# Another order for the opening of an expert phase: up products, gate transposes, roundings and weight splits

**Profile.** How to read it: one execution, slowest core, us unless ns; L and a number is a source line. 1 busy time by engine, 2 the same in 40 slices (tenths; PEclk the granted TensorE clock), 3 DMA queues, 4 the chain that set the end, 5 groups by cost and what they waited for, 6 DMA issues and landing times.

```text
span 143.0 us, 2399 instructions; the slowest of 8 cores (142.5 to 143.0 us)
## 1 busy us (share of the span) xinstructions
PE 132.4 (93%) x901; PEld 117.0 (82%) x901; DVE 85.4 (60%) x202; ACT 71.0 (50%) x125; POOL 29.8 (21%) x35
## 2 busy tenths in 40 slices
PE   6999999988599989999999999999999999999920
PEld 6878878866488889888999899989998999899920
DVE  3034489296789897654577432869654545445491
ACT  5044798796953453666735534443535344444100
POOL 8100046981999300000000000004000000000040
PEclk9999999999999999999999999998999999999995
DMA  4899999200599991000000469970400000000004
GB/s 94 233 290 296 323 345 323 104 5 9 124 290 181 257 274 53 0 0 5 0 0 9 140 250 265 293 229 1 149 5 0 0 0 0 0 7 0 0 0 147
DMA packets 6363, 16.80 MB, mean 117 GB/s; under 512 B 816, under 2 KB 1840, under 8 KB 6352
## 3 DMA queue, kind: packets, MB, share of 16 engines
q1 hardware_dynamic: 6352, 16.65, 40.2%
HBM read 15.53 MB, written 1.11 MB: 116 GB/s over the span
## 4 chain that ended last, share of the span: by engine, by line
PE 76%; DVE 12%; DMA 6%; issue 2%; ACT 1%; DVEq 0%; ACTq 0%
PE up_ps L760 26%; PE m L778 17%; PE acc L778 13%; DMA gates<-gate_dram 4%; PE up_ps L567 3%; DVE h_lo L1051 3%; DVE h_gelu L1060 3%; PE up_ps L573 2%; PE acc L682 2%; PE acc L674 1%; PE m L730 1%; PE m L703 1%; DMA gate_dram<-gate_t 1%; PE m L586 1%; DVE ln_stats L922 1%
## 5 line engine op out<-in xcount | busy, mean ns | idle before, releaser
L1051 DVE TENSOR_TENSOR h_lo<-h_gelu,h_hi 128x512 fp32r<-128x512 f32 x36 | 26.8, 749 | 22.0 <-ACT h_hi L477 21.9
L477 ACT ACTIVATE h_hi<-h_gelu 128x512 fp32r<-128x512 f32 x36 | 22.6, 630 | 24.2 <-DVE h_gelu L1060 16.7
L466 ACT ACTIVATE h_gelu<-up_ps 128x512 f32<-128x512 f32 x36 | 21.2, 593 | 24.0 <-PE up_ps L760 19.7
L1060 DVE TENSOR_TENSOR h_gelu<-h_gelu,gates 128x512 f32<-128x512 f32 x32 | 24.6, 771 | 14.2 <-ACT h_gelu L466 13.7
L760 PE MATMUL up_ps<-x1t_hi,up_hi 128*128 128x512 f32 x72 | 28.8, 400 | 0.0
L760 PE MATMUL up_ps<-x1t_hi,up_lo 128*128 128x512 f32 x72 | 28.5, 396 | 0.0
L357 POOL TENSOR_TENSOR ln_rstd<-ln_var_eps,mhalf 128x2 f32<-128x2 f32 (+1 forms) x9 | 6.6, 758 | 104.0 <-DVE ln_var_eps L932 104.0
L778 PE MATMUL acc<-dn_hi,h_hi 128*128 128x256 f32 x72 | 20.6, 286 | 2.3 <-DVE h_lo L1051 2.3
L760 PE MATMUL up_ps<-x1t_lo,up_hi 128*128 128x512 f32 x72 | 22.4, 392 | 0.0
L778 PE MATMUL m<-dn_hi,h_lo 128*128 128x256 f32 x72 | 20.5, 284 | 0.0
L778 PE MATMUL m<-dn_lo,h_hi 128*128 128x256 f32 x72 | 20.5, 284 | 0.0
(11 more groups left out here) (143 smaller groups left out, 168.6 us busy)
## 6 DMA issues: line engine op xcount, KB each, us to landing
gates<-gate_dram SPq DMA_DIRECT2D x16, 512.0 KB, 7.9
gates<-up_t SPq DMA_DIRECT2D x5, 384.0 KB, 12.3
gates<-down_t SPq DMA_DIRECT2D x5, 384.0 KB, 12.7
x_t<-xt SPq DMA_DIRECT2D x4, 256.0 KB, 6.3
x_tok<-xt_prefix SPq DMA_DIRECT2D x2, 512.0 KB, 7.1
out<-out_tok SPq DMA_DIRECT2D x3, 256.0 KB, 2.7
h_gelu<-up_t SPq DMA_DIRECT2D x1, 384.0 KB, 9.2
h_gelu<-down_t SPq DMA_DIRECT2D x1, 384.0 KB, 9.6
```

The source lines that it names most:

```text
L466: act.activation(h_gelu[:, (NE * t + u) % NHG, :], up_ps[u % NUP][:, :], ACT.Gelu).then_inc(gelu_done, 1)
L477: act.activation(h_hi[:, u % RING, :], h_gelu[:, g % NHG, :], ACT.Copy).then_inc(hi_done, 1)
L1051: dve.tensor_tensor(h_lo[:, u % RING, :], h_gelu[:, (NE * t + u) % NHG, :], h_hi[:, u % RING, :].bitcast(F32), ALU.subtract).then_inc(lo_d ...
L1060: dve.tensor_tensor(held, held, gates[:, r, :], ALU.mult)\
```

**Old kernel.**

| | before |
|---|---|
| time, median of 3 (lowest to highest) | 144.6 us (144.47 to 144.82) |
| the profiled execution: time / span of its slowest core | 144.74 us / 143.0 us |
| TensorE (PE) matmul busy | 132.4 us, 93% |
| VectorE (DVE) busy | 85.4 us, 60% |
| ScalarE (ACT) busy | 71.0 us, 50% |
| GpSimd (POOL) busy | 29.8 us, 21% |
| chain that ended last | PE 76%, DVE 12%, DMA 6%, issue 2% |

**Task.**

```python
x = _layernorm(x + attention(x))           # 4 sequences of 2048 tokens, 256 wide
up_s = jnp.einsum('th,seh->tse', xt, shared_up)             # 2 shared experts, 128 wide
shared = jnp.einsum('tse,she->th', gelu(up_s), shared_down)
probs = softmax(xt @ router_w.T)                             # 16 routed experts
topk_p, topk_i = top_k(probs, 4)
gate = zeros_like(probs).at[arange(T)[:, None], topk_i].add(topk_p)
up_r = jnp.einsum('th,reh->tre', xt, routed_up)
act = gelu(up_r) * gate[:, :, None]
routed = jnp.einsum('tre,rhe->th', act, routed_down)
x = _layernorm(x + shared + routed)
```

**Change tried.** TensorE makes the up product of expert 3 ahead of the gate transposes of the first tile, and that of expert 5 ahead of the first two down products. ScalarE rounds weight parts in the order (1,1), (2,0), (2,1) around the router's copy and exponential, makes the roundings of the first two experts directly behind their Gelus, and copies the transposed gates after the third Gelu. The low parts of weight parts (1,0) and (4,1) go from GpSimd to VectorE, which makes (1,0) ahead of the router and its first two expert low parts ahead of the second half of the moments. GpSimd has two rounds of four parts, where it had six and then four.

```diff
-        BY_DVE = ((2, 1), (3, 1))
+        BY_DVE = ((1, 0), (2, 1), (3, 1), (4, 1))
...
-            for c, k in parts[:6]:
+            for c, k in parts[:4]:
                 split_low(c, k)
             for a, b in PAIRS:
                 rstd(ln1, 1, a, b)
-            for c, k in parts[6:]:
+            for c, k in parts[4:]:
                 split_low(c, k)
...
             split(1, 0)
             front_o(1, 1)
+            split(1, 1)
             front_lgt(0)
-            split(1, 1)
             split(2, 0)
+            split(2, 1)
             front_exp(0)
...
             gelu(0, 0)
             gelu(0, 1)
-            split(2, 1)
+            high(0, 0)
+            high(0, 1)
+            gelu(0, 2)
             front_gate(0)
-            gelu(0, 2)
             split(3, 0)
+            gelu(0, 3)
             split(3, 1)
-            high(0, 0)
-            gelu(0, 3)
-            high(0, 1)
             split(4, 0)
             gelu(0, 4)
...
                 up(0, 1)
                 up(0, 2)
+                up(0, 3)
                 front_gatet(0)
-                for u in range(3, 5):
-                    up(0, u)
+                up(0, 4)
+                up(0, 5)
                 down(0, 0)
                 down(0, 1)
-                for u in range(5, 8):
-                    up(0, u)
+                up(0, 6)
+                up(0, 7)
                 front_x1t(1, range(NCH))
...
             front_o(1, 1)
+            split_low(1, 0)
             router_shift(0)
             front_moments(1, 0)
             router_gate(0)
-            front_moments(1, 1)
-            split_low(*BY_DVE[0])
             low(0, 0)
             low(0, 1)
+            front_moments(1, 1)
+            split_low(2, 1)
             for i in range(2):
                 front_x1(1, i)
-            split_low(*BY_DVE[1])
+            split_low(3, 1)
+            split_low(4, 1)
             gate(0, 2)
```

**Estimate beforehand.** The prediction took TensorE to bound the kernel once the experts run; filled waits (1.04 + 1.66 us) and a shorter gates chain (2.5 us) agreed on about 2.5 us saved, giving 142.2 us, range 141.4 to 143.8.

**Effect.** New time over old: 0.9876, so faster.

The changed kernel takes 143.34 us (median of 4, 143.02 to 143.52) against 144.71 us (144.47 to 145.35): a ratio of 0.9876, 95% interval 0.9834 to 0.9917. That is 1.4 us faster, inside the range forecast, where 2.4 us were expected. The profiled execution took 143.37 us, its slowest core (core 2) a span of 141.6 us.

A forecast was written before the change was run, and what follows sets the result against it.

The forecast's parts named there:

- The two TensorE waits of 1.04 and 1.66 us are filled: Opening, before the gate transposes and first down products: reordered up products fill both waits; tenth up product ends about 2.7 us earlier.
- The gates land 0.35 us later and VectorE begins its products then; it has room for its two extra parts meanwhile: Opening: gates land near 42.4 instead of 42.04 us, the transfer still costing 6.40 us; VectorE fits two extra parts while waiting.
- GpSimd ends near 44 us, so only one gate product is stretched: Behind the gates: GpSimd, with eight parts instead of ten, ends near 44 us; one gate product costs 2 us, later operations about 0.7 each.
- The third low part is ready 2.5 us earlier: End of the chain through the gates: VectorE's third low part is ready near 45.8 instead of 48.26 us.
- Both sides, TensorE's idle times and the chain through the gates, give about 2.5 us: Opening: TensorE's filled waits (1.04 + 1.66 us) and the earlier low part (2.5 us) were said to agree on the gain.
- The later stages keep the gain: After the opening: later stages are dense TensorE work, so the gain of about 2.5 us stays to the end.
- A slower end, if the new VectorE part ahead of the router is stretched and delays the gates: Ahead of the router's maximum: VectorE's new part, stretched beside GpSimd, delays the gates; kernel takes 145.4 us; chance of slower 0.08.

**Why the prediction was right in direction and too large.**

The main cause of the gain is the assignment of the weights' low parts, above all that of weight part (4,1), the down part of the fifth chunk, to VectorE. Before, all three VectorE operations between the landing of the gates and the third low part (two gate products and the subtraction) ran beside GpSimd's weight parts and took 6.2 us on the profiled core, up to 2.34 us each. Now GpSimd ends 2.0 us earlier and the third takes 0.68 us. Positions are counted from the start of the first tile's logits transposes, and the opening ends where the eleventh up product starts: at +29.41 us before and +28.00 after. With the new orders kept and parts (1,0) and (4,1) given back to GpSimd it ended at +29.33 on the one core that kept the full clock, so the assignment is worth 1.33 of the 1.41 us there; with the old orders kept and the assignment changed alone it ended at +28.28, worth 1.13. With part (4,1) alone given back it ended at +28.90 on three cores at the full clock and later on two at a lower one, so that part is worth 0.90 us or more on these five; on the other three cores, where the gates landed earlier, it is worth 0.25. The other 0.43 us go with the early round of six parts, which kept the layer norm's power waiting on GpSimd; no run isolated it.

GpSimd's lines around that power (`ln_rstd`), behind which its last round begins, on core 7 before:

```profile
35.27 1.82 POOL L351 TENSOR_TENSOR up_lo<-gates,up_hi 128x768 fp32r<-128x768 f32 x1 [3.59 <-ACT up_hi L379]
37.05 1.79 POOL L357 TENSOR_TENSOR ln_rstd<-ln_var_eps,mhalf 128x2 f32<-128x2 f32 x2
38.81 1.86 POOL L351 TENSOR_TENSOR up_lo<-gates,up_hi 128x768 fp32r<-128x768 f32 x1
```

and on core 2 after:

```profile
35.69 1.27 POOL L357 TENSOR_TENSOR ln_rstd<-ln_var_eps,mhalf 128x2 f32<-128x2 f32 x1 [3.91 <-DVE ln_var_eps L933]
36.92 6.88 POOL L351 TENSOR_TENSOR up_lo<-gates,up_hi 128x768 fp32r<-128x768 f32 x3
```

Point by point:

- *The two TensorE waits of 1.04 and 1.66 us are filled.* Right; neither is there after, and the tenth up product began 3.1 us earlier, at +16.6 instead of +19.7, where 2.7 were forecast. But that alone is worth nothing: with TensorE's old order put back in the changed kernel the first wait returned, 1.15 us, the later one of 1.36 us went, and the opening ended at +28.01 instead of +28.00. TensorE works in order, and time gained ahead of the third down product is given back there, as its low part is not ready.
- *The gates land 0.35 us later and VectorE begins its products then; it has room for its two extra parts meanwhile.* The gate transposes began 0.15 us later (+5.50 instead of +5.35). The first product did begin at 42.04 us (+14.27, against +14.0 to +14.7 before), but not because of the gates: VectorE was busy with weight part (4,1), 2.59 us beside GpSimd, until that moment, and on the profiled core the gates cost no wait. The room was there on five cores: with part (4,1) given back to GpSimd VectorE waited 1.96 to 2.80 us for the gates on them, and 0.26 to 1.53 us on the other three.
- *GpSimd ends near 44 us, so only one gate product is stretched.* This step failed. GpSimd ended at 46.05 us (45.7 counted as on the core of the forecast), and both gate products were stretched, 4.56 us for two, where 2 and 0.7 were forecast. The forecast took two parts off GpSimd's end, at 1.8 us or more each. But the last round has four parts before and after (8.9 and 9.1 us); it only begins 2.3 us earlier, at +9.15 instead of +11.41, behind the layer norm's power. That power waited for the sixth early part before and waits for VectorE's variance now: 3.91 us of idle time on GpSimd, in which one part less in the early round buys nothing. Part (1,0) lies there; giving it back ended the opening 0.16 us earlier. The new order of VectorE, with its first two low parts ahead of that variance, has a share in the wait: with the assignment changed alone GpSimd ended at +17.76 instead of +18.28, and one gate product alone was stretched. And the extra part that VectorE took beside GpSimd stretched a part of GpSimd, to 2.54 us, where it took 1.83 with part (4,1) given back and VectorE waiting.
- *The third low part is ready 2.5 us earlier.* Mis-sized: it came 1.42 us earlier, and so did the end of the opening. Where GpSimd's last two parts were left out, the low part came another 2.6 to 3.1 us earlier, the three stalls ahead of down products went on five of eight cores, and the kernel took 141.59 us: the mechanism was right, and two of the three stretched operations are still in the changed kernel.
- *Both sides, TensorE's idle times and the chain through the gates, give about 2.5 us.* The sum of TensorE's idle times is no estimate of a gain as long as the low part is late; that it agreed with the other number was chance.
- *The later stages keep the gain.* Right: from the eleventh up product to the end of the span, core 2 takes 85.8 us before and 85.9 us after.
- *A slower end, if the new VectorE part ahead of the router is stretched and delays the gates.* It did not come: part (1,0) took 0.98 us there, VectorE still waited 0.84 us for the logits behind it, and the router began at +0.50 as before.

The orders are not quite idle: with the assignment changed alone and every order old the opening ends at +28.28, 0.28 us behind the changed kernel. There TensorE, not the low part, is the later one. The changed kernel with TensorE's old order alone put back differs from that kernel only in the orders of ScalarE and VectorE, and it ended at +28.01: so these two orders bring the 0.27 us. Their earlier roundings and low parts let the first down product start at +8.66 instead of +10.39, without the wait of 1.66 us. Which of the two orders it needs was not run.

**What to carry to other kernels.**

Where two engines stretch each other, ask of each piece of work that is moved whether it brings forward the end of the other engine's work beside the critical operations. Here a part of the last round did, by 0.90 us or more on five of eight cores; a part of an earlier round, with idle time behind it, did not. A wait of an in-order engine is worth removing only if the next thing it needs is ready as well, so follow the chain to the last late input before adding idle times up. Count a stretched neighbour in both directions: the part that VectorE took over cost 2.59 us instead of 0.95, and stretched a part that was left on GpSimd from 1.83 to 2.54 us.

**What the runs showed of the hardware.**

VectorE and GpSimd stretched each other as if they took turns. A GpSimd part of 128x768 took 1.83 us alone, 2.29 us beside a run of VectorE's 128x512 operations, and those took 2.28 to 2.34 us instead of 0.68: one operation of each in 2.29 us, which is GpSimd's 1.83 and 0.46 more. DMA traffic did not do it: two gate products took 1.28 us with the DMA engines 0.96 busy and GpSimd still.

The Trainium skill, page "SBUF — State Buffer", section "SBUF: two separate sides", says that VectorE operations with two SBUF inputs and GpSimd share a port pair under an exclusive lock for the whole instruction, and that DMA does not contend with the engines. The trace agrees with both as far as the numbers above go; that the lock holds for the whole instruction they do not show, as the 0.46 us left to a VectorE operation are less than the 0.68 us that it takes alone.

A stall of TensorE cost more than the idle time listed for it. The three of the changed kernel are listed with 1.36, 0.33 and 0.40 us, 2.09 in all; where they vanished, with GpSimd's last two parts left out, the opening ended 2.83 us earlier. In a run of down products a matmul starts every 0.12 us and is drawn 0.28 us long, so 0.16 us of each wait lie under the drawn end; behind a wait the first is drawn 0.36 to 0.39 us long, and the next starts 0.19 to 0.22 us later, another 0.07 to 0.10. For three stalls that makes the 0.74 us between 2.09 and 2.83. The Trainium skill, page "Perfetto Trace Analysis", section "Tensor Engine Instruction (MATMUL, LD_WEIGHTS)", says that the end of a matmul is an estimate of the profiler; these rows fit that.

A long wait was followed by a lower clock on most cores. With parts (1,0) and (4,1) given back to GpSimd in the new order TensorE stood for 2.7 us ahead of the third down product, on core 2 and on core 5 alike. From 42 to 60 us, core 2 first and core 5 second (the window; busy us and instructions of PE, PEld, DVE, ACT and POOL; granted clock, DMA share, GB/s):

```profile
42.00:60.00 18.00, 14.99 (x96) 13.63 (x95) 15.17 (x18) 7.42 (x14) 5.82 (x3) 0.91 0.70 156
```

```profile
42.00:60.00 18.00, 14.54 (x100) 12.99 (x99) 15.43 (x17) 7.15 (x13) 6.10 (x3) 1.00 0.68 152
```

The granted clock averaged 0.91 on core 2, and on all others but core 5: part of the stretch at 1.2 GHz. On core 5 it stayed at 2.4 GHz. The eleventh up product started at +29.99 on core 2 and +29.33 on core 5. Why one core kept its clock stays open. The profiled core of the changed kernel, with its longest stall at 1.36 us, kept the full clock through the opening.
